# Two-layer experts: weights resident on the chip, the first product as three single-pass ones, split weights copied into slots

## The edit

In all three phases, the first-layer weights of all eight experts are loaded once through a two-buffer stage, and ScalarE and VectorE split each into a high and a low fp32r part (2 MB each) that stay in `k.context`; the second-layer weights (2 MB) stay in `w2`. The rows of a block are split too, by a ScalarE copy and a VectorE subtraction, and the first product is made by `mm3`: twelve matmuls of 256 columns. In `m0` and `m1`, DMA copies the block's split first-layer weights (256 KB high, 256 KB low) from the resident ones into one of two slots; the copy for block b+2 waits for the end of the first product of block b. In `m3` the resident weights are read in place. The second product reads `w2` at a place held in a register. Biases keep loads of their own. The buffer of turned rows becomes two, and two buffers of a later attention phase move from `k.context` to `k.arena`.

```diff
-        raw = k.sb(f"{name}_raw", [128, RAW, WC], F32, here)
+        raw = k.sb(f"{name}_raw", [128, STAGE, UP], F32, here)
+        w2 = k.sb(f"{name}_w2", [128, E * UP], F32, here)
+        resident = k.context[:].rearrange("p t s d -> p (t s d)")
+        w1h, w1l = (resident[:, part * E * UP:(part + 1) * E * UP] for part in range(2))
         xr = k.select[:, :2 * ROWS_IN * TPB * DW].bitcast(F32).rearrange("p (s t d) -> p s t d", s=ROWS_IN, d=DW)
-        xt = k.sb(f"{name}_xt", [128, 2, B], F32, here)
+        xh, xl = (k.xn[:, 1, part * 2 * B:(part + 1) * 2 * B].rearrange("p (u t) -> p u t", t=B) for part in range(2))
+        slot = k.xn[:, 0, :4 * UP].rearrange("p (u h w) -> p u h w", u=2, h=2)
...
-        pst = k.ps(f"{name}_pst", here)
+        pst = [k.ps(f"{name}_pst{u}", here) for u in range(2)]
...
-            psz = k.ps(f"{name}_psz", here)
+            psz = pst[1]
...
+            def fetch_expert(e):
+                if e >= STAGE:
+                    sp.wait_ge(w1_low.sem, w1_low.done(e - STAGE))
+                sp.dma_start(raw[:, e % STAGE], w_dram[:, e * WC:e * WC + UP]).then_inc(w1_in[e % STAGE].sem, 16)
+                sp.dma_start(w2[:, e * UP:(e + 1) * UP], w_dram[:, e * WC + UP:(e + 1) * WC]).then_inc(w2_in[e].sem, 16)
...
-            def fetch_weights(n):
...
-                sp.dma_start(raw[:, v], w_dram[:, bass.ds(e * WC, WC)]).then_inc(w_in[v].sem, 16)
...
+            def fill_slot(b):
+                if fixed or b >= blocks:
+                    return
+                if b % LOAD == 0:
+                    place_of.update(expert_places(mybir.EngineType.SP, b))
+                at = place_of.pop(b)
+                if b == 0:
+                    sp.wait_ge(w1_low.sem, w1_low.done(E - 1))
+                    if shared:
+                        sp.wait_ge(first.sem, first.done(2 * steps - 1))
+                if b >= 2:
+                    sp.wait_ge(b_first.sem, b_first.done(2 * (b - 2) + 1))
+                for part, source in enumerate((w1h, w1l)):
+                    sp.dma_start(slot[:, b % 2, part].bitcast(F32), source.bitcast(F32)[:, bass.ds(at, UP)]).then_inc(slot_filled[b % 2].sem, 16)
...
+            for e in range(E):
+                fetch_expert(e)
+            if bias:
+                for n in range(min(RAW, loads)):
+                    fetch_bias(n)
             if early < TILES * top:
                 sp.wait_ge(sent.sem, sent.done(TILES * top - early - 1))
             for b in range(ROWS_IN):
                 fetch_rows(b)
+            fill_slot(0)
+            fill_slot(1)
             for b in range(blocks):
+                fill_slot(b + 2)
...
-                if b > 0:
-                    pe.wait_ge(kept.sem, kept.done(b - 1))
+                if b >= 2:
+                    pe.wait_ge(kept.sem, kept.done(b - 2))
+                elif b == 1 and shared:
+                    pe.wait_ge(zout.sem, zout.done(CHUNKS - 1))
                 for i in range(TPB):
-                    last = pe.transpose(pst[:, D * i:D * i + D], xr[:, b % ROWS_IN, i, :D], k.ident[:])
+                    last = pe.transpose(pst[b % 2][:, D * i:D * i + D], xr[:, b % ROWS_IN, i, :D], k.ident[:])
...
             def up(b):
-                n = load_of(b)
-                pe.wait_ge(w_in[n % RAW].sem, w_in[n % RAW].done(n // RAW))
+                if fixed and b % many == 0:
+                    pe.wait_ge(w1_low.sem, w1_low.done(b // many))
+                if not fixed:
+                    pe.wait_ge(slot_filled[b % 2].sem, slot_filled[b % 2].done(b // 2))
...
-                        last = pe.matmul(psu[b % 2][:, f * B:f * B + B], raw[:, n % RAW, f * D:f * D + D],
-                                         xt[:, b % 2], start=True, stop=True)
+                        if fixed:
+                            w = slice(b // many * UP + f * D, b // many * UP + f * D + D)
+                            weights = (w1h[:, w], w1l[:, w])
+                        else:
+                            weights = (slot[:, b % 2, part, cols(f, D)] for part in range(2))
+                        last = mm3(pe, psu[b % 2][:, f * B:f * B + B], *weights, xh[:, b % 2], xl[:, b % 2])
...
                         last = pe.matmul(psy[b % 2][:, D * i:D * i + D], hf[:, b % 2, f * B + D * i:f * B + D * i + D],
-                                         raw[:, v, UP + f * D:UP + f * D + D], start=f == 0, stop=f == FT - 1)
+                                         w2[:, f * D:][:, bass.ds(at, D)], start=f == 0, stop=f == FT - 1)
...
+            def weights_high(e):
+                act.wait_ge(w1_in[e % STAGE].sem, w1_in[e % STAGE].done(e // STAGE))
+                act.activation(w1h[:, cols(e, UP)], raw[:, e % STAGE], ACT.Copy).then_inc(w1_high.sem, 1)
+
+            def take_x(b):
+                act.wait_ge(turned.sem, turned.done(b))
+                if b >= 2:
+                    act.wait_ge(b_first.sem, b_first.done(2 * (b - 2) + 1))
+                act.activation(xh[:, b % 2], pst[b % 2][:, :B], ACT.Copy).then_inc(x_high.sem, 1)
...
+                    if 1 <= t <= E:
+                        weights_high(t - 1)
+                act.wait_ge(hsplit.sem, hsplit.done(2 * steps - 1))
+            else:
+                for e in range(E):
+                    weights_high(e)
+            take_x(0)
+            take_x(1)
+            curve(0)
+            for b in range(blocks):
+                if b + 2 < blocks:
+                    take_x(b + 2)
+                if b + 1 < blocks:
+                    curve(b + 1)
...
+            def weights_low(e):
+                dve.wait_ge(w1_high.sem, w1_high.done(e))
+                high_part = w1h[:, cols(e, UP)].bitcast(F32)
+                dve.tensor_tensor(w1l[:, cols(e, UP)], raw[:, e % STAGE], high_part, ALU.subtract).then_inc(w1_low.sem, 1)
...
             def keep_x(b):
-                dve.wait_ge(turned.sem, turned.done(b))
+                dve.wait_ge(x_high.sem, x_high.done(b))
                 if b >= 2:
                     dve.wait_ge(b_first.sem, b_first.done(2 * (b - 2) + 1))
-                dve.tensor_copy(xt[:, b % 2], pst[:, :B]).then_inc(kept.sem, 1)
+                dve.tensor_tensor(xl[:, b % 2], pst[b % 2][:, :B], xh[:, b % 2].bitcast(F32), ALU.subtract) \
+                    .then_inc(kept.sem, 1)
...
+            if not shared:
+                for e in range(E):
+                    weights_low(e)
...
-        prob = spare[:, :N].bitcast(F32).rearrange("p (s g c) -> p s g c", s=2, g=GROUPS)
-        got = spare[:, N:N + N // 2].bitcast(F32).rearrange("p (s t d) -> p s t d", s=2, t=TPC)
+        prob = k.arena[:, :N].rearrange("p (s g c) -> p s g c", s=2, g=GROUPS)
+        got = k.arena[:, N:N + N // 2].rearrange("p (s t d) -> p s t d", s=2, t=TPC)
```

More of the change, by code:

```diff
@@ L629, in table @@
         link(dve, dve.tensor_scalar(k.expert_of[:, :blocks], ps[:, :blocks], float(self.E - 1), None, ALU.min))
+        link(dve, dve.tensor_scalar(k.expert_of[:, NBLOCKS:NBLOCKS + blocks], ps[:, :blocks], float(self.E - 1), float(CH),
+                                    ALU.min, ALU.mult))
         link(dve, dve.tensor_copy(self.limit[:], ps[:, 128:128 + blocks]))
@@ L1186, in _ @@
             link(dve, dve.tensor_scalar(k.expert_of[:, :blocks], ps_tab[:, :blocks], float(E - 1), None, ALU.min))
+            link(dve, dve.tensor_scalar(k.expert_of[:, NBLOCKS:NBLOCKS + blocks], ps_tab[:, :blocks], float(E - 1), float(CH),
+                                        ALU.min, ALU.mult))
             link(dve, dve.tensor_copy(limit[:, :blocks], ps_tab[:, 128:128 + blocks]))
@@ L1212, in moe_phase @@
     OUT = 4
+    STAGE = 2
+    LOAD = 8
     with ExitStack() as here:
-        raw = k.sb(f"{name}_raw", [128, RAW, WC], F32, here)
+        raw = k.sb(f"{name}_raw", [128, STAGE, UP], F32, here)
+        w2 = k.sb(f"{name}_w2", [128, E * UP], F32, here)
+        resident = k.context[:].rearrange("p t s d -> p (t s d)")
+        w1h, w1l = (resident[:, part * E * UP:(part + 1) * E * UP] for part in range(2))
         xr = k.select[:, :2 * ROWS_IN * TPB * DW].bitcast(F32).rearrange("p (s t d) -> p s t d", s=ROWS_IN, d=DW)
-        xt = k.sb(f"{name}_xt", [128, 2, B], F32, here)
+        xh, xl = (k.xn[:, 1, part * 2 * B:(part + 1) * 2 * B].rearrange("p (u t) -> p u t", t=B) for part in range(2))
+        slot = k.xn[:, 0, :4 * UP].rearrange("p (u h w) -> p u h w", u=2, h=2)
         hf = k.sb(f"{name}_hf", [128, 2, HB], F32, here)
@@ L1237, in moe_phase @@
             zout = k.counter("y_kept", CHUNKS, slots=1)
-        per = 16 * (3 if bias else 1)
         sent = k.counter("rows_sent", TILES * top - early, 16, slots=0)
@@ L1243, in moe_phase @@
         xb = k.sb(f"{name}_xb", [128, ROWS_IN, TPB, DW], F32, here) if sides else None
-        w_in = [k.counter(f"w_in{v}", -(-(loads - v) // RAW), per, slots=0) for v in range(RAW)]
+        w1_in = [k.counter(f"w_in{v}", E // STAGE, 16, slots=0) for v in range(STAGE)]
```

(69 more changed lines are left out.)

## The computation

```python
def _L0_xattn_ref(x, context, Wg, bg, W1, b1, W2, b2):
    logits = jnp.einsum('bsd,de->bse', context, Wg) + bg
    scores_topk, idx_topk = jax.lax.top_k(logits, K)
    weights = jax.nn.softmax(scores_topk, axis=-1)
    combine = jnp.sum(jax.nn.one_hot(idx_topk, E, dtype=weights.dtype) * weights[..., None], axis=-2)
    h = jax.nn.relu(jnp.einsum('bsd,edf->bsef', x, W1) + b1)
    y = jnp.einsum('bsef,efd->bsed', h, W2) + b2
    out = jnp.einsum('bsed,bse->bsd', y, combine)
    return out
```

## Where the time went without the edit

| | before |
|---|---|
| median of 3 executions | 1805.1 us |
| lowest and highest | 1803.34 and 1822.96 us |
| span of the profiled execution | 1799.3 us |
| TensorE matmul busy | 1483.5 us, 82% |
| VectorE / ScalarE / GpSimd busy | 1085.3 / 970.7 / 1021.0 us |
| first product L1398, records / busy | 880 / 212.2 us |
| second product L1411, records / busy | 1760 / 213.7 us |
| mean granted TensorE clock, share of full speed | 0.903 |
| expert blocks at work, roughly | 115 to 260, 447 to 592 and 938 to 1064 us |

### Profiler output for the unedited kernel

One profiled execution on the slowest core, in us unless ns is written; L12 is line 12 of the kernel. 1 busy time (PEld: TensorE's weight loads), 2 busy tenths in 40 slices (PEclk: granted clock), 3 DMA queues, 4 the chain that ended last, 5 costly groups with the idle time before them and its releaser, 6 DMA issues. The chain is left out here.

```text
span 1799.3 us, 35290 instructions
## 1 busy us (share of the span) xinstructions
PE 1483.5 (82%) x10675; PEld 1248.6 (69%) x10675; DVE 1085.3 (60%) x3439; ACT 970.7 (54%) x2090; POOL 1021.0 (57%) x1509
## 2 busy tenths in 40 slices
PE   5649984399999388777829967999999998999997
PEld 4439983287999277666719965777777766888865
DVE  7612227555222488767833345888888886746677
ACT  3414437375333189766714434777776665666543
POOL 5725552485455755654444556686442775657676
PEclk9869995599999689888859985999999989999999
DMA  8968853211787533322047824443243453576622
GB/s 305 336 183 232 234 158 117 81 45 55 228 252 224 138 104 93 95 74 76 25 152 241 283 82 126 128 112 97 72 107 106 131 190 111 163 209 180 181 68 76
DMA packets 216152, 264.06 MB, mean 147 GB/s; under 512 B 35792, under 2 KB 164448, under 8 KB 215200
## 3 DMA queue, kind: packets, MB, share of 16 engines
q1 hardware_dynamic: 194592, 217.21, 40.7%
q0 software_dynamic: 21376, 44.61, 7.6%
HBM read 158.87 MB, written 102.83 MB: 145 GB/s over the span
## 5 line engine op out<-in xcount | busy, mean ns | idle before, releaser
L1326 POOL DMA_INDIRECT out_rows<-m_yr,ids x220 | 211.0, 959 | 257.9 <-DVE ids L1520 151.5
L1453 ACT ACTIVATE m_hf<-m_psu,m_b 128x256 f32<-128x256 f32 x284 | 116.6, 471 | 202.4 <-PE m_psu L1398 202.3
L1411 PEld LDWEIGHTS m_psy<-m_raw,m_hf 128*128 128x128 f32 x1760 | 213.3, 192 | 5.5
L1398 PE MATMUL m_psu<-m_xt,m_raw 128*128 128x256 f32 x880 | 212.2, 385 | 3.9 <-DVE m_xt L1496 2.7
L1411 PE MATMUL m_psy<-m_raw,m_hf 128*128 128x128 f32 x1760 | 213.7, 275 | 0.0
L3848 DVE TENSOR_REDUCE a_mx<-a_pss 128x4 f32<-128x512 f32 x256 | 172.9, 678 | 37.1 <-PE a_pss L3593 33.3
L3761 ACT ACTIVATE Y<-a_psx 128x512 f32<-128x512 f32 x256 | 151.4, 598 | 52.9 <-PE a_psx L3610 44.0
L1398 PEld LDWEIGHTS m_psu<-m_xt,m_raw 128*128 128x128 f32 x880 | 161.1, 193 | 22.7 <-issue 4.8
L3610 PEld LDWEIGHTS a_psx<-a_stat,a_ring 128*128 128x128 f32 x1024 | 153.1, 202 | 22.1 <-issue 11.3
L2921 PE MATMUL a_pso<-context,select 128*128 128x128 f32 x1024 | 151.2, 297 | 20.0 <-POOL select L2838 20.0
L2921 PEld LDWEIGHTS a_pso<-context,select 128*128 128x128 f32 x1024 | 148.2, 213 | 25.9 <-POOL select L2838 21.4
(11 more groups left out here) (539 smaller groups left out, 3609.6 us busy)
## 6 DMA issues: line engine op xcount, KB each, us to landing
m_raw<-in_L0x_w SPq DMA_DIRECT2D x39, 512.0 KB
m_raw<-in_L0f_w SPq DMA_DIRECT2D x39, 512.0 KB
select<-in_rows SPq DMA_DIRECT2D x110, 136.0 KB
last_rows<-xn SPq DMA_DIRECT2D x24, 512.0 KB
a_ring<-mov_long SPq DMA_DIRECT2D x384, 32.0 KB
a_stat<-stat_long SPq DMA_DIRECT2D x48, 256.0 KB
m_xr<-last_rows SPq DMA_DIRECT2D x96, 128.0 KB
out_rows<-m_yr SPq DMA_DIRECT2D x96, 128.0 KB
```

The costliest lines, as they stand in the source:

```text
L1326: pool.indirect_dma_start(k.out_rows[:], bass.IndirectOffsetOnAxis(ap=k.ids[:, n:n + 1], axis=0), yr[:, b % OUT, i], None).then_inc(y_out[ ...
L1398: last = pe.matmul(psu[b % 2][:, f * B:f * B + B], raw[:, n % RAW, f * D:f * D + D], xt[:, b % 2], start=True, stop=True)
L1411: last = pe.matmul(psy[b % 2][:, D * i:D * i + D], hf[:, b % 2, f * B + D * i:f * B + D * i + D], raw[:, v, UP + f * D:UP + f * D + D], st ...
L1453: last = act.activation(hf[:, b % 2, part], psu[b % 2][:, part], func, bias=b1[:, v, f:f + 1])
```

## Forecast, written ahead of the run

The prediction took TensorE to bound the blocks. Its terms, -32 us on the first product, +14 for starts and +12 for saving lost with two slots, summed to -6 us, or 1799 us, range 1770 to 1850.

## Timing with the edit

Slower: a run takes 4.9% more time than it did.

The kernel became slower. After the change it takes 1899.0 us (median of 4 executions, 1893.1 to 1902.3), beside 1805.9 us before. The ratio is 1.049, 95% interval 1.044 to 1.054. The profiled execution after took 1895.8 us, with a span of 1894.1 us.

A forecast was written before the change was run, and what follows sets the result against it.

The forecast's parts named there:

- The saving on TensorE: First product of each block, twelve matmuls of 256 columns: 1.44 us for 1.73, saving 32 us over 110 blocks.
- The step that failed: First two phases, two slots for five buffers: about 0.15 us of the saving lost on each of 78 blocks, 12 us.
- a DMA share that it put at 0.93: First two phases: the same bytes per block in a period of 3.44 us, raising the DMA engines' share from 0.86.
- The starts: Start of first and third phases: 4 MB must come first, about 7 us more each, 14 us; the second is covered.
- The strongest way to the other side: On-chip copies slower or too late in 78 blocks: 4.2 us each, 37 us more, 1847 us; slower by over 1%: 0.35.

## Afterwards

### Why the prediction was wrong

The prediction was 1799 us, in a range of 1770 to 1850, likeliest no change. The kernel went from 1805.9 to 1899.0 us.

**The main cause** of the 93 us is that in the first expert phase the copies of a block's weights into a slot (one of two) were issued late, because they stand in SyncE's order behind a wait of the bias loads; DMA was not short of speed. SyncE issues, for each block, the slot copies, the rows and the bias loads, one after the other. In the first expert phase the bias load for block b+5 waits until the output rows of block b are kept, and the slot copy for block b+3 stands behind it. That phase went from 149.6 to 215.9 us. With each bias load asked for one block later, so that its wait is for rows already kept, and with the same loads and copies made, it took 163.2 us and the kernel 1830.8. With the same wait put into the second phase, which has no biases, that phase went from 139.4 to 166.5 us. Part of the loss came as a lower clock of TensorE: it was busy for 157 us at a mean of 0.90 of full speed, where the same number of matmuls took 137 us at 0.99 in the second phase, and 137 at 0.97 in the first with bias loads left out, when the pauses were gone.

**The saving on TensorE was right.** For twelve single-pass matmuls in place of four f32 ones it was put at 0.29 us a block (1.44 for 1.73). In the second phase a block came down from 3.73 to 3.45 us, a matmul of 256 columns took the 0.12 us that was estimated, and the third phase, which copies nothing, took 113.8 us in place of 125.1, or 0.35 us a block.

**The step that failed** is the one that priced what the change moves: "only two slots stand where five buffers stood, so I expect about 0.15 us of the saving lost on each of 78 blocks, 12 us". It spread a small loss over both phases with slot copies, beside a DMA share that it put at 0.93. In the steady part of the second phase there was no such loss: it ran at 3.45 us a block, at a share of 0.86 (550 to 610 us), and the phase took 8.3 us less than before. In the first phase, where the sum left 39 x 0.14 = about 5 us of gain, 66.3 us were lost, at a DMA share of 0.47 over the phase, against 0.77 over the second. The copies were not slow, they were issued late. The prediction looked at when a slot comes free (after the first product of two blocks earlier) and at the bytes, and not at what stands ahead of the copy on the engine that issues it. The wait for kept output rows was already in the profile before: SyncE stood in it for 37.7 us in the first phase, 33 times, as this row of the waits of before over that phase says (114 to 264 us; total, times, longest).

```profile
SPq L1270 <- DVE m_yr L1529: 37.7, 33, 8.7
```

With five buffers ahead it cost TensorE next to nothing (busy for 148.6 of 150 us); with two slots the same wait grew to 61.7 us and landed on TensorE as 58.5 us of waiting for copies. The page "DMA: Bandwidth & Descriptors" of the Trainium skill, in its section "Anatomy of one DMA — SWDGE (gpsimd) path", says that DMA engines wait on no semaphore and that any such wait happens on the issuing sequencer before dispatch. That section describes DMAs issued by GpSimd; for SyncE, which issues these, the 61.7 us in which it stood in the wait and issued nothing agree.

**A second step was missing: SyncE's own time.** The sum had no term for it. With each bias load asked for one block later, SyncE still needed 3.9 us for a block's reading and issuing, above TensorE's 3.45. Reading the experts of eight bias loads at once, in place of one for each block, took the first phase from 163.2 to 147.0 us and the kernel to 1801.0, level with before (ratio 0.997, interval 0.992 to 1.002). With the bias loads left out from the sixth block on, in place of that, the phase took 140.4 us, as the second does.

**The starts were right in mechanism and too small in size.** The prediction had 7 us each for the later start of the first and the third phase, since all experts' weights have to come first. Measured to the first turn of rows they were 12.4 and 11.4, 24 in place of 14. The first product of the first phase came 14.9 us later (130.44 for 115.53). SyncE took 24.8 us (98.67 to 123.50) from the first expert load to the first request for rows, the last 8.4 of them on five bias loads, where before it took 10.0 us. The 11.4 us do not come from the two buffers that were moved in the attention phase ahead of the third: the matmuls that read one of them run over 264.8 us before (632.9 to 897.7) and 265.1 after (703.8 to 968.9), and from there to the first turn it is 40.6 and 51.3 us.

**The strongest way to the other side** had been given as copies that run slower or arrive too late for two slots, 4.2 us a block in both phases, 1847 us. Arriving too late was what happened, but in one phase and at about 5.5 us a block (215.9 us for 39), so that even this fell 52 us short of the 1899.0. Running slower was not what happened: the second phase made the same copies at 3.45 us a block.

**The last two phases** are 24 us longer in the profiled execution (18.1 and 6.1), and the change does not touch their code. Most of it lies in a stretch at the lower clock. The two kernels at the same place in the attention phase, just after the load of the last experts is issued, after and then before:

```profile
1546.00:1597.00 51.00, 50.12 (x328) 38.93 (x328) 30.22 (x110) 22.63 (x47) 24.98 (x43) 0.52 0.40 151
```

```profile
1475.00:1485.00 10.00, 10.00 (x82) 7.54 (x84) 6.62 (x22) 5.87 (x13) 5.46 (x8) 0.62 0.90 380
1485.00:1526.00 41.00, 33.79 (x325) 24.91 (x317) 25.43 (x99) 22.65 (x48) 24.08 (x37) 0.92 0.33 114
```

After the change TensorE stays near 1.2 GHz (0.52) for 51 us, with the engine busy for 50 of them. Before, it stays near that for about 10 us and then goes back towards 2.4 GHz. It did 328 matmuls in 51 us after, and 407 before. That this comes from timing and not from code is supported by two runs whose last two phases are the same code as after the change. With bias loads later and experts read eight at a time they took 458.8 and 278.1 us, as before (458.0 and 277.9). With the first phase alone put back as before the change, the profiled execution had the same long stretch, again just after that load:

```profile
1465.00:1516.00 51.00, 50.30 (x330) 38.95 (x328) 29.85 (x109) 22.97 (x48) 24.54 (x42) 0.52 0.40 151
```

So the stretch needs neither the late copies nor the changed first phase. Whether the change makes it likelier is open. All four executions after it had a mean clock of 0.874 to 0.880, while executions of the kernel before had 0.890 to 0.909; about 0.01 of that gap is, by an estimate from the windows over it, the first phase itself (216 us at 0.90 in place of 150 us at 0.98).

So the 94.8 us between the two profiled spans are +66.3 in the first phase's blocks, +23.8 in two starts, -19.6 in the blocks of the other two, +24.2 behind, and +0.1 between.

### What to carry to other kernels

When a deep prefetch is replaced by a shallow one, list what stands ahead of the new copy on the engine that issues it, waits and register reads included. A wait that five buffers hid becomes part of the loop with two. Put the copy with the least slack first, and ask for what has slack (here the biases, with five buffers) a block later, so that its wait is for work already done when SyncE comes to it. Add up the issuing engine's own time for one block as well: here it was 3.9 us against 3.45 of arithmetic, and it showed only once the wait was gone. A low DMA share beside a TensorE that waits for DMA is a reason to look at when the transfers were issued: here the share was 0.47, and the copies were late and not slow.

### What the runs showed of the hardware that was not expected

- Copies from memory on the chip to memory on the chip, 512 KB a block, kept up with one block in 3.45 us beside the other traffic, in the second phase. When one was late, 4.0 us passed from its first issue to the first matmul that used it in the first phase (237.47 to 241.49), and 3.7 in the second with the added wait (608.89 to 612.62).
- Issuing costs SyncE real time: 1.14 us for the two slot copies of a block, 0.53 to 0.56 us for one load of rows, 0.33 us for each of the two loads of a bias, and 1.1 us from the end of one issue to the next around the reading of one expert into a register.
- The clock that one kernel is granted differs from one execution to the next, and its time with it: in 13 executions of the kernel before the mean was 0.901 to 0.907 in six (1801.8 to 1805.8 us) and 0.890 to 0.897 in seven (1817.3 to 1821.0 us). The page "TensorE: Matmul & The Clock Gate" of the Trainium skill, in "Part 1: The HAM clock gate", says that the clock's gating is not aligned with a kernel's start, so that the moment of its change varies from run to run. The spread would fit that. The long stretch at the lower clock, told of above, is of the size of the difference, but that it makes it was not shown, as only one execution of the kernel before was profiled.
- A busy TensorE can stay at the lower level for long: 51 us, busy for 50.12 of them. Shortly ahead of it (1485 to 1536) the engine had been busy for 48.32 of 51 us at full clock.
